# Tables of edges made in pieces inside the first projection of a graph network, and the loads at the kernel's start put in another order

**Profiler page.** How to read it: one execution, slowest core, us unless ns; L and a number is a source line. 1 busy time by engine, 2 the same in 40 slices (tenths; PEclk the granted TensorE clock), 3 DMA queues, 4 the chain that set the end, 5 groups by cost and what they waited for, 6 DMA issues and landing times. The chain is left out here.

```text
span 3056.4 us, 49529 instructions
## 1 busy us (share of the span) xinstructions
PE 2436.0 (80%) x8560; PEld 1353.5 (44%) x8561; DVE 1890.5 (62%) x7136; ACT 1265.9 (41%) x4233; POOL 1009.8 (33%) x1153
## 2 busy tenths in 40 slices
PE   0498999939990998999679950469899999999990
PEld 0264555525550564555345520435445555555540
DVE  4655999969998567999879989442222222222225
ACT  1000999938884006999668854200000000000000
POOL 1001566637771004666367725041010110101105
PEclk9899999969995999999779975579999999999995
DMA  3002788828891006888468940520251351222107
GB/s 121 21 27 72 257 265 266 261 82 302 303 293 72 37 21 207 264 263 267 130 232 306 305 150 36 199 100 26 71 207 46 125 189 51 103 92 97 46 31 257
DMA packets 144225, 473.78 MB, mean 155 GB/s; under 512 B 21807, under 2 KB 45792, under 8 KB 144142
## 3 DMA queue, kind: packets, MB, share of 16 engines
q0 software_dynamic: 67552, 326.22, 32.0%
q1 hardware_dynamic: 68578, 124.96, 12.5%
q10 hardware_dynamic: 8032, 21.93, 1.8%
HBM read 433.66 MB, written 39.53 MB: 155 GB/s over the span
## 5 line engine op out<-in xcount | busy, mean ns | idle before, releaser
L878 POOL DMA_INDIRECT lg_hse<-hs_table,src_columns x368 | 352.9, 959 | 541.9 <-POOLq L753 397.6
L1232 PE MATMUL ag_ps<-ag_msg,ag_oh 128*128 128x388 f32 x1472 | 486.6, 494 | 24.4 <-ACT ag_msg L1247 24.2
L976 PE MATMUL lg_ps<-hd_parts,lg_ohT 128*128 x2208 | 439.6, 329 | 49.6 <-ACT lg_ohT L1024 26.8
L1247 ACT ACTIVATE ag_msg<-ag_hse,logits 128x96 f32<-128x96 f32 x1472 | 410.0, 361 | 100.4 <-DMA ag_hse<-hs_table,src_columns 82.5
L878 POOL DMA_INDIRECT ag_hse<-hs_table,src_columns x368 | 367.2, 998 | 173.2 <-issue 109.7
L1076 DVE CUSTOM_DVE_ANT_0 lg_tt<-lg_tt,lg_arow 128x96 f32<-128x96 f32 x2208 | 408.3, 247 | 0.0
L1232 PEld LDWEIGHTS ag_ps<-ag_msg,ag_oh 128*128 128x128 f32 x1472 | 282.1, 192 | 228.4 <-issue 32.4
L976 PEld LDWEIGHTS lg_ps<-hd_parts,lg_ohT 128*128 128x128 bf16 x2208 | 208.7, 97 | 307.4 <-issue 187.1
L1948 ACT ACTIVATE routed_su<-routed_su 128x512 f32<-128x512 f32 x46 | 28.9, 629 | 702.4 <-DVE routed_su L2007 702.4
L980 PE MATMUL lg_ps<-lg_hse,ident 128*128 128x388 f32 x736 | 300.5, 490 | 0.0
L1865 PE MATMUL routed_psG<-Wg,routed_xT 128*128 x552 | 248.8, 601 | 9.5 <-issue 9.5
(11 more groups left out here) (361 smaller groups left out, 3497.3 us busy)
## 6 DMA issues: line engine op xcount, KB each, us to landing
lg_dstrow<-sorted_dst SPq DMA_DIRECT2D x184, 128.0 KB, 4.9
pair_rows<-routed_y ACTq DMA_DIRECT2D x46, 384.0 KB, 2.3
Wu<-in_L_ffn_Wu_dram SPq DMA_DIRECT2D x9, 1536.0 KB, 7.1
Wg<-in_L_ffn_Wg_dram SPq DMA_DIRECT2D x9, 1536.0 KB, 10.8
Wd<-in_L_ffn_Wd_dram SPq DMA_DIRECT2D x9, 1536.0 KB, 14.7
hs_table<-proj_row SPq DMA_DIRECT2D x20, 388.0 KB, 2.3
lg_hse<-hs_table,src_columns POOLq DMA_INDIRECT x368, 5.2
ag_hse<-hs_table,src_columns POOLq DMA_INDIRECT x368, 4.6
```

The source lines that it names most:

```text
L878: self.pool.indirect_dma_start(self.hse[:, k, j, :], None, self.K.hs_tab, bass.IndirectOffsetOnAxis(ap=self.K.srccol[:, 2 * n + j:2 * n + ...
L976: last = pe.matmul(ps[q][j][:, a, 0:HW], ohT[:, k % ONEHOT_SLOTS, j * P:(j + 1) * P], K.hdp[:, bass.ds(b, 1), part_, a * HW:(a + 1) * HW], ...
L1232: last = pe.matmul(ps[k][:, a, 0:HW], oh[:, k, j, :], msg[:, k, j, a * HW:(a + 1) * HW], start=(j == 0), stop=(j == 1))
L1247: last = act.activation(msg[:, k, 1, at:at + HD], hse[:, k, 1, at:at + HD], ACT.Copy, scale=K.lg[:, bass.ds(n, 1), H + h:H + h + 1].rearra ...
```

**Timings so far.**

| | us |
|---|---|
| median of 3 runs | 3063.95 (3060.15 to 3067.84) |
| the profiled execution's own time | 3058.1 |
| its span in the trace | 3056.4 |
| first load issued, first statistics of the nodes (L193) | 3.10, 15.60 |
| last normalised tile done on VectorE; edges' loads issued | 30.3; 31.4 |
| copies of the sorted edges issued | 40.1 to 41.8 |
| `edge_tables`: first and last VectorE steps | 44.06 to 92.9 |
| of these, wait for the gathered rows | 60.3 to 76.1 |
| `segment_tables`: VectorE | 93.4 to 119.7 |
| first turn, first product of `project` | 120.14, 122.74 |
| last store of `project`, next stage's first load | 289.84, 292.56 |

**Computes.**

```python
x = x + gnn(layernorm(x)); x = x + ffn(layernorm(x))

def gatv2_layer(x, Ws, bs, Wd, bd, attn, src, dst):     # twice, Ws and Wd are 768x768
    hs = (x @ Ws + bs).reshape(N, H, HD)                # N = 1250, H = 8, HD = 96
    hd = (x @ Wd + bd).reshape(N, H, HD)
    hs_e = hs[src]
    e = leaky_relu(hs_e + hd[dst], 0.2)
    logits = einsum('ehd,hd->eh', e, attn)
    ex = exp(logits - segment_max(logits, dst)[dst])
    alpha = ex / segment_sum(ex, dst)[dst]
    return elu(segment_sum(alpha[..., None] * hs_e, dst))
```

**Modification.**

- The nodes' load moves into `order_edges`, behind the small loads of the edges and ahead of the weights' loads, which now stand ahead of the small stores `tails`; its block ends when those stores have landed. The copies of the sorted edges and then the normalisation follow. The nodes land in the memory of `hd_parts`.
- `edge_tables` and `segment_tables` become the class `Tables`: two generators, one for VectorE and one for TensorE, cut by `yield` into pieces. In the first `project` each engine runs one piece after each product (VectorE: after each taking out, and one ahead of the first). All TensorE pieces but the first come after nine more products.
- Wd is loaded and waited for first, Ws apart. `pen_end` becomes a view of `pen_start` shifted by one, so one copy falls away. One cast of the gathered rows is added.
- The rows `on_w` and `on_b` are loaded in the last normalisation of the network, ahead of its load of x, and no longer in `node_update`.

```diff
-def order_edges(nc, K, src, dst):
+def order_edges(nc, K, A, x_in, arrived, start):
...
+                half = NT // 2
+                sp.dma_start(x_in[:, 0:half, :], x[0:half * P, :].rearrange("(t p) d -> p t d", p=P))\
+                  .then_inc(arrived[0], 16)
+                sp.wait_ge(x_padded, 1)
+                sp.dma_start(x_in[:, half:NT - 1, :], x[half * P:(NT - 1) * P, :].rearrange("(t p) d -> p t d", p=P))\
+                  .then_inc(arrived[1], 16)
+                sp.dma_start(x_in[0:NLAST, NT - 1, :], x[(NT - 1) * P:N, :]).then_inc(arrived[1], 16)
+                start(sp)
                 sp.wait_ge(tails_set, 2)
                 sp.dma_start(K.srt_src[0:1, E:ES], tails[:, 0, :]).then_inc(tails_out, 16)
                 sp.dma_start(K.srt_dst[0:1, E:ES], tails[:, 1, :]).then_inc(tails_out, 16)
...
+                dve.memset(x_in[:, NT - 1, :], 0.0).then_inc(x_padded, 1)
...
+class Tables:
...
+    def pe(self, pe):
+
+        K = self.K
+        pe.wait_ge(self.starts_counted, 1)
+        pe.matmul(self.ps[0][:, 0:NT + 1], K.ones[0:EL, :], self.cnt[:, :], start=True, stop=True)\
+            .then_inc(self.starts_summed, 1)
+        for _ in range(PE_ROWS):
+            yield
+
+        pe.wait_ge(self.rows_made, 1)
+        for i in range(2):
+            for j in range(2):
+                last = pe.transpose(self.ps[1][:, (2 * i + j) * P:(2 * i + j) * P + NG],
+                                    self.rows_f[0:NG, i, j * P:(j + 1) * P], K.ident[0:NG, 0:NG])
+        last.then_inc(self.rows_turned, 1)
+        yield
+
+        pe.wait_ge(self.copies_made, 1)
+        for i in range(3):
+            if i == 2:
+
+                pe.wait_ge(self.taken, 1)
+            for c in range(4 * i, 4 * i + 4):
+                last = pe.transpose(self.ps[i % 2][:, c % 4 * P:(c % 4 + 1) * P],
+                                    self.drep[:, c * TPC:(c + 1) * TPC, :].rearrange("p t h -> p (t h)"), K.ident[:, :])
+            last.then_inc(self.turned, 1)
+            if i:
+                yield
+
+        pe.wait_ge(self.ends_made, 1)
+        pe.matmul(self.ps[1][0:H, 0:2 * NTP], K.sel_head[:, :], self.spread[:, :, :].rearrange("p a t -> p (a t)"),
+                  start=True, stop=True).then_inc(self.first_last, 1)
+        yield
+
+        pe.wait_ge(self.links_made, 1)
+        pe.matmul(self.ps[0][:, 0:2 * NTP], K.sel_headT[:, :], self.link[:, :, :].rearrange("h a n -> h (a n)"),
+                  start=True, stop=True).then_inc(self.links_spread, 1)
+
+    def dve(self, dve):
...
+        for b in range(NB + 1):
+            step(dve.tensor_scalar(self.junk[:, :], K.dallf[:, :], float(P * b), 0.0, ALU.is_lt, ALU.add,
+                                   accum_out=self.cnt[:, b:b + 1]))
+        dve.engine_nop().then_inc(self.starts_counted, 1)
+        yield
+
+        dve.wait_ge(self.starts_summed, 1)
+        step(dve.tensor_copy(st[:, :], self.ps[0][:, 0:NB + 1]))
...
+        yield
+        dve.wait_ge(self.iota_made, 1)
...
+        step(dve.tensor_reduce(blk[:, :], grid[:, :, 0:NB], AX.X, ALU.add))
+        yield
...
+        step(dve.tensor_reduce(tmp[:, :], grid[:, :, :], AX.X, ALU.add))
+        yield
+        step(dve.scalar_tensor_tensor(out=offf[:, :], in0=ig[:, :], scalar=float(GE), in1=tmp[:, :],
+                                      op0=ALU.mult, op1=ALU.add))
...
+        dve.engine_nop().then_inc(self.units_made, 1)
...
+        step(dve.memset(K.dcolf[:, NTILE:NTP], float(SENTINEL)))
+        yield
+        yield
+        yield
+
+        rows_f, moved = self.rows_f, self.moved
+        dve.wait_ge(self.rows_in, 32 * UNITS)
+        step(dve.tensor_copy(moved[:NG, :, :], self.rows[:NG, :, :]))
+        step(dve.tensor_copy(rows_f[:NG, :, :], moved[:NG, :, :]))
+
+        w, by = UNITS * UNIT, UNIT // 2
+        while by:
+            step(dve.tensor_scalar(bit[:, 0:1], first[:, :], float(by), None, ALU.is_ge))
...
+            w, by = w - by, by // 2
+            if by in (8, 2):
+                yield
+        dve.engine_nop().then_inc(self.rows_made, 1)
+        yield
+
+        dve.wait_ge(self.rows_turned, 1)
...
+        dve.tensor_copy(self.drep[:, :, :], K.dcolf[:, :].rearrange("p (t h) -> p t h", h=1)
+                        .broadcast_to([P, NTP, H])).then_inc(self.copies_made, 1)
+        yield
+
+        dT, ends, spread, link, whole, linkT = self.dT, self.ends, self.spread, self.link, self.whole, self.linkT
+        for i in range(3):
+            dve.wait_ge(self.turned, i + 1)
+            dve.tensor_copy(dT[:, 4 * i:4 * i + 4, :].rearrange("p c l -> p (c l)"), self.ps[i % 2][:, :])\
+                .then_inc(self.taken, 1)
+            if i == 1:
+                yield
+        dve.wait_ge(self.taken, 3)
+        step(dve.tensor_copy(ends[:, 0, :], dT[:, :, 0]))
+        step(dve.tensor_copy(ends[:, 1, :], dT[:, :, P - 1]))
+        spread_ends(dve, K, spread, ends).then_inc(self.ends_made, 1)
+        yield
...
+        step(dve.memset(K.pen_start[:, :, 0:1], -BIG))
+        step(dve.memset(K.pen_end[:, NC - 1, P - 1:P], -BIG))
+        step(dve.tensor_tensor(K.pen_start[:, :, 1:P], dT[:, :, 1:P], dT[:, :, 0:P - 1], ALU.is_equal))
+        step(penalty(K.pen_start[:, :, 1:P], K.pen_start[:, :, 1:P]))
+
+        dve.wait_ge(self.first_last, 1)
+        step(dve.tensor_copy(self.fl[:, :, :, :].rearrange("h a c t -> h (a c t)"), self.ps[1][0:H, 0:2 * NTP]))
...
+        dve.tensor_copy(link[:, 1, 0:NTP - 1], link[:, 0, 1:NTP]).then_inc(self.links_made, 1)
+        dve.wait_ge(self.links_made, 1)
+        yield
+        step(dve.tensor_tensor(whole[:, :], first_, last_, ALU.is_equal))
+        for a in range(2):
+            step(dve.tensor_tensor(K.pen_carry[:, a, :], whole[:, :], link[:, a, :], ALU.mult))
+            step(penalty(K.pen_carry[:, a, :], K.pen_carry[:, a, :]))
+        for a, pen in ((0, K.pen_first), (1, K.pen_last)):
+            e = ends[:, a, :].rearrange("p (c l) -> p c l", l=1).broadcast_to([P, NC, P])
+            step(dve.tensor_tensor(pen[:, :, :], dT[:, :, :], e, ALU.is_equal))
+        yield
+        dve.wait_ge(self.links_spread, 1)
+        own_tile(dve, K, step, linkT, self.ps[0][:, 0:2 * NTP], spread)
+        for a, pen in ((0, K.pen_first), (1, K.pen_last)):
+            lk = linkT[:, a, :].rearrange("p (c l) -> p c l", l=1).broadcast_to([P, NC, P])
+            step(dve.tensor_tensor(pen[:, :, :], pen[:, :, :], lk, ALU.mult))
+            step(penalty(pen[:, :, :], pen[:, :, :]))
+            yield
+
+
+PE_ROWS = 9
...
-    K.node_weights_in = ctx.enter_context(stage_semaphore(nc, f"node_weights_in{l}"))
+    K.node_weights_in = [ctx.enter_context(stage_semaphore(nc, f"node_weights_in{l}{i}")) for i in range(2)]
 
     def start(sp):
-        for w, dram in ((K.Ws, "L0_gnn_Wsrc"), (K.Wd, "L0_gnn_Wdst")):
-            sp.dma_start(w[:, :, :], A[dram][l].rearrange("(k p) n -> p k n", p=P)).then_inc(K.node_weights_in, 16)
+        for i, (w, dram) in enumerate(((K.Wd, "L0_gnn_Wdst"), (K.Ws, "L0_gnn_Wsrc"))):
+            sp.dma_start(w[:, :, :], A[dram][l].rearrange("(k p) n -> p k n", p=P)).then_inc(K.node_weights_in[i], 16)
     return start
 
 
...
+            beside = tables.pe(pe) if tables is not None else iter(())
             turn(0)
-            pe.wait_ge(K.node_weights_in, 32)
             for t in range(NT):
 
                 pe.wait_ge(hT_made, t + 1)
                 for i, (s, W) in enumerate(((1, Wd), (0, Ws))):
+                    if t == 0:
+
+                        pe.wait_ge(K.node_weights_in[i], 16)
                     if t >= 1:
...
+                    next(beside, None)
+            for _ in beside:
+                pass
...
+            beside = tables.dve(dve) if tables is not None else iter(())
+            next(beside, None)
...
+                        next(beside, None)
...
-        K.pen_start = sb("pen_start", [P, NC, P], F32)
-        K.pen_end = sb("pen_end", [P, NC, P], F32)
+        K.pen = sb("pen", [P, NC * P + 1], F32)
+        K.pen_start = K.pen[:, 0:NC * P].rearrange("p (c l) -> p c l", l=P)
+        K.pen_end = K.pen[:, 1:NC * P + 1].rearrange("p (c l) -> p c l", l=P)
...
-                order_edges(nc, K, A["src"], A["dst"])
-                edge_tables(nc, K, start)
-                segment_tables(nc, K)
-            project(nc, K, 0, A)
+                x_in = K.hdp[:, :, 0:2, :].rearrange("p t a n -> p t (a n)").bitcast(F32)[:, :, 0:DM]
+                arrived = [c2.enter_context(stage_semaphore(nc, f"nodes_arrived{i}")) for i in range(2)]
+                order_edges(nc, K, A, x_in, arrived, start)
+                norm_block(nc, K, "ln_in", x_in, K.h, arrived=arrived)
+                project(nc, K, 0, A, Tables)
...
-            x_in = c2.enter_context(nc.sbuf_tensor("x_in", [P, NT, DM], F32))
-            first_loads(nc, K, A, x_in)
-            norm_block(nc, K, "ln_in", x_in, K.h)
-        with ExitStack() as c2:
```

(178 more changed lines are left out.)

130 lines of the change are left out of this document (2 added, 128 removed).

**Estimate beforehand.** The prediction took a chain of stages not bound by TensorE up to 120 us, then a TensorE-bound projection; -76.0 + 9.5 + 6.8 + 7 = -52.7 us gave 3011 us, range 2994 to 3026.

**Effect.** New time over old: 0.9832, so faster.

The changed kernel takes 3011.7 us (median of 4 runs, 3010.15 to 3014.34) against 3062.64 us before (4 runs, 3060.15 to 3067.84): ratio 0.9832, 95% interval 0.9815 to 0.9849. The profiled execution took 3010.15 us, its span is 3008.4 us.

What follows compares the result with a forecast made beforehand.

Steps and rivals of the forecast that it cites:

- Main cause: Both table stages, 76.0 us, leave the path; their 49.2 us of VectorE work fits 60 us of idle time in the projection.
- The new order of the loads loses time: Before the projection: small stores wait behind the weights, normalisation starts at 37.5 instead of 15.6 us; 9.5 us lost.
- Given back inside the projection: In the first projection: 6.8 us of TensorE table work and about 7 us of stalls are added back.
- table work: In the projection, bound by TensorE, its own work on the tables adds 1.48 + 5.27 = 6.8 us.
- stalls: In the projection TensorE waits for VectorE pieces (rotated rows, links) standing behind a 7 us taking out: about 7 us.
- the way to a slower kernel: In the projection, stalls keep TensorE's clock down; twenty products take 10.91 us, not about 8: 58 us more, 3069 us.

**Why the prediction was right, and where its terms missed.**

**Main cause: right.** The claim was that the two table stages, 49.5 and 26.5 us on the path, would vanish into the time in which VectorE idles during the projection, about 6 us per node tile and 60 us in all, for 49 us of work. In the traces VectorE's busy time in the projection rose by 47.9 us, from 97.1 to 145.0, and its wait of 15.8 us for the gathered rows is gone. With the tables alone put back into a block ahead of the projection the kernel took 3067.16 us against 3011.70: the hiding is worth 55.5 us, that is 72.4 us of tables less some 15 us given back in the projection. That is more than the whole gain of 50.9 us (3062.64 - 3011.70); with the tables in a block of their own, the rest of the change gives nothing and costs a little.

**The new order of the loads loses time: right, and the size nearly.** I said that the block with the check would end only when its small stores land behind the weights, so that normalisation would begin at 37.5 us; it began at 35.8, and the projection at 51.6 instead of the predicted 53.5. With the weights queued one block later, and nothing else changed, the kernel took 2998.1 us, and normalisation began at 23.5. With the nodes loaded first and the check behind the normalisation again, it took 2996.9. So the start as built costs 13.6 and 14.8 us against orders that were to be had. Against the kernel before, whose check ended at about 43.9 us, the start loses 51.6 - 43.9 = 7.7 us where I had 9.5. But at that point the kernel before had not loaded its weights: it issued their loads at 43.98 and 44.46 us, and they landed at 52.6 and 58.5, hidden behind the tables. An estimate from these rows: with the old start and the tables inside the projection, the first product could not have begun before 52.6 us, against 54.15 in the changed kernel. So by this estimate the new start loses at most 1.5 us beside interleaved tables, and not 7.7; no run has that arrangement.

**Given back inside the projection: the sum right, one term too high and one left out.** Predicted were 6.8 us of table work on TensorE and 7 us of stalls, 13.8 in all; the projection grew from 172.4 to 186.8 us, 14.4. The stalls were 4.97 + 2.37 = 7.3 us, at the two places that I named, the turning of the gathered rows and the links. The table work was only 0.29 + 0.88 + 1.04 + 0.60 + 0.81 + 0.91 = 4.5 us: before, 5.27 us of it ran in a stretch at a granted clock of 0.65, and I carried it over as it stood; between products most of it runs at the full clock. In its place stood a slow product, which I had kept only as the way to a slower kernel: behind the wait of 4.97 us, in which the granted clock averaged 0.85, the next product took 10.24 us instead of 7.9, at a granted clock of 0.77, partly at 1.2 and partly at 2.4 GHz. That is 2.3 us. The table work had been put too high by as much (6.8 against 4.5 us), so it is partly luck that the sum came out within 0.6 us. The clock was back at 1.00 for the product after it. Asking for the rows two products later removed wait and slow product both and left one wait of 1.3 us for a buffer; the projection took 179.9 us, and the kernel 3003.5.

**The way to a slower kernel did not come.** I had feared that stalls would keep all twenty products at 10.9 us. Besides the first product (10.98 us, as before the change 10.91), only the one behind the longest wait was slow. How long a product behind a wait takes was not fixed: in the run with the weights queued one block later the product behind the 2.4 us wait took 9.70 us too, and in the other four traces with that wait 8.01.

**Behind the projection no change shows**, as the prediction took for granted. The two traces differ there by 6.1 us, most of it in the routing stage, 62.1 against 68.7 us. A second trace of the unchanged kernel before had 69.1 us in that stage and 2774.2 us behind the projection, more than the changed kernel's 2769.9. The move of two loads from the node update into the last normalisation was not run by itself; what it is worth lies within this spread, and so does the difference between the 54.1 us that the change gained up to the projection's end (68.5 - 14.4) and the 50.9 us of the medians.

**What to carry to other kernels.**

A chain of small steps on one engine costs its whole length while the others stand still; cut into pieces and run between the steps of a stage that another engine bounds, it costs only what that engine must do itself and wait for, and what a wait costs it in clock (here 14.4 us of projection for 72.4 us of tables). Look for the place where the bounding engine asks for a piece right behind a taking out that its partner still has to do: asking two products later was worth 8 us here. And a block that waits for a small store also waits for the large load queued ahead of it: start that load in the block after. Before a later start is counted as a loss, look at what it has loaded by then.

**What the runs showed of the hardware.**

- Two stores of 318 words each, queued on SyncE behind the nodes and 4.7 MB of weights, held their block so long that the next one issued its first copy at 31.91 us; queued behind the nodes alone, at 19.50. From the issue of the second store to its landing SyncE waited 11.3 and 11.5 us; what differed was when it could be issued, 19.02 and 6.48 us.
- SyncE's issue of a load or store can take long when much is queued ahead: behind the nodes and Wd the issue of Ws took 5.75 us, and that of the small store behind it 6.52. With the stores right behind the nodes, and the weights one block later, a store took 0.26 and Ws 0.53.
- In the routing stage, whose TensorE work comes in short bursts behind a stage without any, the granted clock differs between executions of one program. The kernel before had the stage at 0.56 on average and 62.1 us long in one trace. In its second, at 0.50, the first 12 of the small products there took 2.63 us instead of 1.69, and the stage 69.1 us. Over eight traces, of six programs that have this stage alike, it took 62.1 us at 0.56, 65.9 at 0.53 and 68.7 to 69.1 at 0.50. The Trainium skill, "TensorE: Matmul & The Clock Gate", Part 1, says that the number of slow matmuls at a kernel's start varies from run to run of the same kernel; here it is a stage late in the kernel, and the spread of 7 us is as large as a term of the sum above. A difference of that size behind the place that was changed needs a second trace of the same kernel before it is given a cause.
